# A two-layer sequence model on one core: the local attention stage written out step by step, with two VectorE operations replaced

## The edit

The loops are gone from the local stage: every engine's steps are written out, and each wait compares with a constant. Stand-in operations disappear: on GpSimd a 1-element `hold_p` add ahead of each rotation, on VectorE a `memset` in the layernorm, on TensorE a one-column `claim` matmul, and on ScalarE the copy of the input tile into `xs`, whose transpose now reads `xa`. On VectorE the norm floor takes a tensor of constants in place of an immediate number, and the layernorm's normalising product takes `rstd` as a broadcast tensor in place of a pointer scalar.

```diff
-        def looped(eng, step, begin):
-            stages(step, begin)
-            with eng.Fori(0, DEPTH - 1) as l:
-                in_layer(eng, step, l)
-                for k in range(BODY + 6, BODY + NT):
-                    step(*across(l, k))
-            in_layer(eng, step, DEPTH - 1)
-            for k in range(BODY + 6, BODY + NT):
-                step(*across(DEPTH - 1, k, NT))
+        FIRST, LAST, ALL = -6, 4, DEPTH * NT
+        def tiles(k):
+            return [Tile(k + d) if 0 <= k + d < ALL else None for d in range(FIRST, LAST + 1)]
+        def unrolled(step, begin):
+            for k in range(begin, ALL - FIRST):
+                step(*tiles(k))
...
-                        pe.wait_ge(xs_copied, p3.N + 1)
-                        pe.transpose(small_ps[:, 0:P], xs[:, p3.s, :], consts.ident[:]).then_inc(xst_psum, 1)
+                        pe.wait_ge(ffn_added, p3.M + 1)
+                        pe.transpose(small_ps[:, 0:P], xa[:, p3.s, p3.j + 1, :], consts.ident[:]).then_inc(xst_psum, 1)
...
                         pe.wait_ge(mask_ready, p1.N + 1)
-                        claim(sim_ps)
                         similarities(p1, lower)
...
-                    if p3:
-                        act.wait_ge(ffn_added, p3.M + 1)
-                        act.copy(xs[:, p3.s, :], xa[:, p3.s, p3.j + 1, :]).then_inc(xs_copied, 1)
...
-                def hold(t, done, other_roped, other):
+                def normed_ready(t, done, other_roped, other):
                     pool.wait_ge(other_roped, other)
                     pool.wait_ge(done, t.N + 1)
-                    pool.tensor_tensor(hold_p[:], consts.zero[:], consts.zero[:], ALU.add)
...
-                    dve.tensor_scalar(sums[:, which, t.s, :], sums[:, which, t.s, :], NORM_FLOOR ** 2, None, ALU.max).then_inc(floor, 1)
+                    dve.tensor_tensor(sums[:, which, t.s, :], sums[:, which, t.s, :], consts.norm_floor[:], ALU.max).then_inc(floor, 1)
...
                         dve.wait_ge(stats_done, 4 * m3.M + 4)
-                        dve.memset(hold[:], 0.0)
...
-                                dve.tensor_scalar(xn[:, s, half * 64:(half + 1) * 64], src, mean_var[:, s, 0:1], rstd[:, s:s + 1],
-                                                  ALU.subtract, ALU.mult).then_inc(xn_done, 1)
+                                dve.scalar_tensor_tensor(xn[:, s, half * 64:(half + 1) * 64], src, mean_var[:, s, 0:1],
+                                                         rstd[:, s:s + 1].to_broadcast([P, 64]), ALU.subtract, ALU.mult).then_inc(xn_done, 1)
...
-                looped(dve, step, -3)
+                unrolled(step, -3)
```

More of the change, by code:

```diff
@@ L918, in local_stage @@
         tables = st.sbuf("tables", [P, 4, TILES, HEAD_DIM])
-        xs = st.sbuf("xs", [P, 2, DIM])
         xs_t = st.sbuf("xs_t", [P, 2, P + 1])
@@ L926, in local_stage @@
         roped = st.sbuf("roped", [P, 2, 2, INNER])
-        hold_p = st.sbuf("hold_p", [P, 1])
         turned = st.sbuf("turned", [P, INNER])
@@ L936, in local_stage @@
         o_t = st.sbuf("o_t", [P, 2, PAIRS, P])
-        zero_b = st.sbuf("zero_b", [P, 1], BF16)
         stats = st.sbuf("stats", [P, 2, 2, 6])
@@ L942, in local_stage @@
         rstd = st.sbuf("rstd", [P, 2])
-        hold = st.sbuf("hold", [P, 1])
         xn = st.sbuf("xn", [P, 2, DIM])
@@ L948, in local_stage @@
         (tables_done,
-         xs_copied, xst_psum, xst_hist, xst_ready, k_psum, q_psum, k_sq, q_sq, k_sum, q_sum, k_floor, q_floor,
+         xst_psum, xst_hist, xst_ready, k_psum, q_psum, k_sq, q_sq, k_sum, q_sum, k_floor, q_floor,
          k_ln, q_ln, k_rnorm, q_rnorm, k_normed, q_normed, k_cos, q_cos, k_sin, q_sin, k_roped, q_roped,
@@ L953, in local_stage @@
             "tables_done "
-            "xs_copied xst_psum xst_hist xst_ready k_psum q_psum k_sq q_sq k_sum q_sum k_floor q_floor "
+            "xst_psum xst_hist xst_ready k_psum q_psum k_sq q_sq k_sum q_sum k_floor q_floor "
             "k_ln q_ln k_rnorm q_rnorm k_normed q_normed k_cos q_cos k_sin q_sin k_roped q_roped "
@@ L976, in local_stage, with __init__ @@
         class Tile:
[L979 to L1002, removed]
+            def __init__(self, n):
+                self.N, self.M, self.s, self.odd = n, n // 2, n % 2, n % 2 == 1
+                self.l, self.at = n // NT, n % NT
+                self.j = self.at // 2
+        FIRST, LAST, ALL = -6, 4, DEPTH * NT
+        def tiles(k):
+            return [Tile(k + d) if 0 <= k + d < ALL else None for d in range(FIRST, LAST + 1)]
         def pair(t):
             return t if t and t.odd else None
[L1008 to L1017, removed]
-        def looped(eng, step, begin):
-            stages(step, begin)
-            with eng.Fori(0, DEPTH - 1) as l:
-                in_layer(eng, step, l)
-                for k in range(BODY + 6, BODY + NT):
-                    step(*across(l, k))
-            in_layer(eng, step, DEPTH - 1)
-            for k in range(BODY + 6, BODY + NT):
-                step(*across(DEPTH - 1, k, NT))
+        def unrolled(step, begin):
+            for k in range(begin, ALL - FIRST):
+                step(*tiles(k))
         with nc.Block() as block:
@@ L1054, in _ @@
                     if n >= 2:
[L1055 to L1058, removed]
+                        keep_values(Tile(n))
+                    move_values(Tile(n))
+                for l in range(DEPTH - 1):
+                    keep_values(Tile(l * NT + 7))
                     sp.wait_ge(tables_done, TILES * l + TILES)
                     front.load_scales(sp, l + 1)
[L1061 to L1065, removed]
+                    move_values(Tile(l * NT + 7))
+                    for n in range(8, 14):
+                        both(Tile(l * NT + n))
+                    keep_values(Tile(l * NT + 14))
                     sp.wait_ge(q_psum, NT * l + NT)
@@ L1069, in _ @@
                     front.load_part(sp, l + 1, 1, wk_loaded)
-                    move_values(Tile(l, 0, 14))
-                    both(Tile(l, 0, 15))
+                    move_values(Tile(l * NT + 14))
+                    both(Tile(l * NT + 15))
                     sp.wait_ge(v_psum, 2 * NT * l + 2 * NT)
                     front.load_part(sp, l + 1, 2, wv_loaded)
-                    both(Tile(l, 0, 16))
-                    both(Tile(l, 0, 17))
-                    keep_values(Tile(l, 0, 18))
+                    both(Tile(l * NT + 16))
+                    both(Tile(l * NT + 17))
+                    keep_values(Tile(l * NT + 18))
                     sp.wait_ge(wo_psum, NT * l + NT)
                     front.load_output(sp, l + 1)
[L1079 to L1082, removed]
+                    move_values(Tile(l * NT + 18))
+                    both(Tile(l * NT + 19))
+                    both(Tile(l * NT + 20))
+                    keep_values(Tile(l * NT + 21))
                     sp.wait_ge(xnt_ready, TILES * l + TILES)
                     front.load_norm(sp, l + 1)
-                    move_values(Tile(l, 0, 21))
-                    keep_values(Tile(l, 0, 22))
+                    move_values(Tile(l * NT + 21))
+                    keep_values(Tile(l * NT + 22))
                     sp.wait_ge(hid_done, 3 * TILES * l + 3 * TILES)
                     front.load_up_bias(sp, l + 1)
-                    move_values(Tile(l, 0, 22))
+                    move_values(Tile(l * NT + 22))
                     sp.wait_ge(up_psum, 2 * TILES * l + 2 * TILES)
@@ L1094, in _ @@
                 for n in range(7, NT):
-                    both(Tile(DEPTH - 1, 0, n))
+                    both(Tile((DEPTH - 1) * NT + n))
             @block.tensor
@@ L1106, in project @@
                 def project(t, part, dst, loaded, done):
-                    if t.at % NT == 0:
+                    if t.at == 0:
                         pe.wait_ge(loaded, 16 * t.l + 16)
@@ L1140, in turn_probs @@
                     mm.then_inc(pt_psum, 1)
-                def claim(dst):
-                    pe.matmul(dst[:, 0:1], consts.ident_b[:], zero_b[:], start=False, stop=False, skip_group_check=True)
                 def mix(t, pairs):
@@ L1293, in step @@
                             pe.wait_ge(v_ready, 2 * p1.N + 2)
-                        if m5.at % NT == 1:
+                        if m5.at == 1:
                             pe.wait_ge(ffn_loaded, FFN_LOADS * m5.l + FFN_LOADS)
@@ L1306, in step @@
                         up((0, 1), up_psum)
-                looped(pe, step, -3)
+                unrolled(step, -3)
             @block.scalar
@@ L1327, in value @@
                     act.wait_ge(v_psum, 2 * t.N + e + 1)
-                    if t.l is not 0 or t.at >= 2:
+                    if t.N >= 2:
                         act.wait_ge(v_kept[t.s], KEEPS * t.M)
@@ L1374, in step @@
                             act.wait_ge(q_normed, p2.N + 1)
-                        row = 0 if p1.at % NT < 2 else 1
+                        row = 0 if p1.at < 2 else 1
```

(25 more changed lines are left out.)

## The computation

```python
# 16 heads of 64, window 32, inner width 1024
a, s = jnp.split(x, 2, -1)                 # shift_tokens: second half one row later
q, k, v = jnp.split(concat([a, shift(s)]) @ Wqkv, 3, -1)
l2norm = lambda t: t / jnp.maximum(jnp.linalg.norm(t, axis=-1, keepdims=True), 1e-12)
q, k = l2norm(q) * q_scale, l2norm(k) * k_scale
q = q * cos * scale + rotate_half(q) * sin * scale
k = k * cos / scale + rotate_half(k) * sin / scale
x = x + local_attention(q, k, v) @ Wo      # each window of 32 sees itself and the one before
xs = shift_tokens(x)
mu = xs.mean(-1, keepdims=True); var = ((xs - mu) ** 2).mean(-1, keepdims=True)
hg = ((xs - mu) / jnp.sqrt(var + 1e-5) * ln_g + ln_b) @ W1 + b1
a, gate = jnp.split(hg, 2, -1)
x = x + a * gelu(gate) @ W2 + b2           # inner width 341
```

## The kernel as it stood

| | before |
|---|---|
| median of 3 runs | 2066.25 us |
| the profiled execution's own time | 2068.33 us |
| its span | 2065.8 us |
| TensorE busy | 1812.2 us (88%), 26421 matmuls |
| VectorE busy | 1749.7 us (85%), 2495 instructions |
| ScalarE busy | 1352.0 us (65%) |
| GpSimd busy | 1206.8 us (58%) |
| window 292 to 2010 us (most of the local stage): TensorE, VectorE busy | 1627.4 us, 1510.8 us |
| mean granted TensorE clock | 0.954 of full speed |

### Its profile

One profiled execution on the slowest core, in us unless ns is written; L12 is line 12 of the kernel. 1 busy time (PEld: TensorE's weight loads), 2 busy tenths in 40 slices (PEclk: granted clock), 3 DMA queues, 4 the chain that ended last, 5 costly groups with the idle time before them and its releaser, 6 DMA issues. The chain is left out here.

```text
span 2065.8 us, 64555 instructions
## 1 busy us (share of the span) xinstructions
PE 1812.2 (88%) x26421; PEld 1318.3 (64%) x26421; DVE 1749.7 (85%) x2495; ACT 1352.0 (65%) x2231; POOL 1206.8 (58%) x997
## 2 busy tenths in 40 slices
PE   3166779999999999998999998999998999999994
PEld 2144546677766667675777775777676777676773
DVE  7986578889898798987989897899897899989884
ACT  3032457677776677776777776777775777777763
POOL 2224377666666566665666675666665666666641
PEclk7588989999999999999999999999999999999998
DMA  0002013223222223222223222223222222322220
GB/s 27 11 0 85 1 49 75 55 61 82 74 70 66 57 61 83 64 74 65 57 60 92 67 65 61 62 62 83 72 63 62 62 76 73 73 68 59 61 61 21
DMA packets 95157, 124.79 MB, mean 60 GB/s; under 512 B 27916, under 2 KB 42192, under 8 KB 94928
## 3 DMA queue, kind: packets, MB, share of 16 engines
q1 hardware_dynamic: 94928, 121.55, 23.4%
HBM read 20.03 MB, written 1.05 MB: 10 GB/s over the span
## 5 line engine op out<-in xcount | busy, mean ns | idle before, releaser
L1436 POOL TENSOR_TENSOR local_roped<-local_roped,local_turned 128x1024 f32<-128x1024 f32 x192 | 453.1, 2360 | 136.1 <-DVE local_roped L1497 121.5
L1429 POOL TENSOR_TENSOR local_turned<-local_normed,local_tables 128x512 f32<-128x512 f32 x384 | 502.2, 1324 | 0.0
L1110 PE MATMUL psum<-front_wqkv,local_xs_t 128*128 128x512 f32 x768 | 383.1, 623 | 20.4 <-issue 16.5
L1425 POOL TENSOR_TENSOR local_hold_p<-all_zero 128x1 f32<-128x1 f32 x192 | 117.5, 612 | 479.4 <-DVE local_normed L1491 466.7
L1485 DVE TENSOR_REDUCE local_sums<-local_squares 128x16 f32<-128x1024 f32 x192 | 232.3, 1210 | 92.4 <-ACT local_squares L1316 92.3
L1491 DVE TENSOR_TENSOR local_normed<-psum,local_rnorm 128x1024 f32<-128x1024 f32 x192 | 229.1, 1193 | 81.4 <-ACT local_rnorm L1323 60.5
L1497 DVE TENSOR_TENSOR local_roped<-local_normed,local_tables 128x1024 f32<-128x1024 f32 x192 | 265.6, 1383 | 12.3 <-DVE local_normed L1491 4.2
L1110 PEld LDWEIGHTS psum<-front_wqkv,local_xs_t 128*128 128x128 f32 x768 | 142.4, 196 | 191.9 <-issue 139.0
L1150 PE MATMUL psum<-front_v_span,local_probs_t 128*32 128x128 f32 x6144 | 208.0, 276 | 31.3 <-DVE local_normed L1491 31.0
L1123 PEld LDWEIGHTS psum<-all_ident,local_roped 128*128 128x128 f32 x1536 | 173.5, 141 | 84.0 <-issue 74.7
L1316 ACT ACTIVATE local_squares<-psum 128x1024 f32<-128x1024 f32 x192 | 197.3, 1028 | 42.6 <-PE psum L1110 42.6
(11 more groups left out here) (208 smaller groups left out, 3243.2 us busy)
## 6 DMA issues: line engine op xcount, KB each, us to landing
front_v_span<-local_v_rows SPq DMA_DIRECT2D x576, 128.0 KB, 2.4
front_v_span<-local_v_rows SPq DMA_DIRECT2D x380, 64.0 KB, 2.0
front_wqkv<-in_L_ffn_Wqkv SPq DMA_DIRECT2D x18, 512.0 KB, 4.0
front_wo<-in_L_ffn_Wo SPq DMA_DIRECT2D x6, 512.0 KB, 5.3
front_w<-in_L_ffn_W SPq DMA_DIRECT2D x6, 341.0 KB
rwkv_xin<-in_L_attn_x SPq DMA_DIRECT2D x2, 512.0 KB, 4.3
all_rotary<-in_rotary SPq DMA_DIRECT2D x1, 1024.0 KB, 6.8
out<-final_y SPq DMA_DIRECT2D x2, 512.0 KB, 3.2
```

What stands on the lines that cost most here:

```text
L1110: mm = pe.matmul(dst[:, c:c + 512], xs_t[:, t.s, 0:P], wqkv[:, part * INNER + c:part * INNER + c + 512], start=True, stop=True)
L1429: pool.tensor_tensor(heads(turned[:])[:, :, half:half + HALF], heads(normed[:, which, t.s, :])[:, :, HALF - half:HEAD_DIM - half], tab[:, ...
L1436: pool.tensor_tensor(roped[:, which, t.s, :], roped[:, which, t.s, :], turned[:], ALU.add).then_inc(roped_done, 1)
```

## Forecast, written ahead of the run

The prediction took TensorE and VectorE to bound each other in the local stage, at 35.52 us a pair of tiles. Taking off 44 us for loop turns and 14 us for steady pairs gave 2066 - 44 - 14 = 2008 us, range 1972 to 2026.

## Measured

Change in run time: -2.4%.

The changed kernel takes 2018.32 us (median of 4 runs, 2013.32 to 2019.27); the kernel before takes 2066.76 us with the same number of runs (2065.49 to 2071.48). The ratio is 0.9757 with a 95% interval of 0.9734 to 0.9779: faster by 48 us. The profiled execution is the fastest of the four (2013.32 us), so the two traces differ by a little more, 2065.8 - 2011.4 = 54.4 us.

A forecast was written before the change was run, and what follows sets the result against it.

The forecast's parts named there:

- the loops' turns: Local stage: pairs of tiles where a loop body ends and the next begins run long; written out, 44 us go.
- a shorter steady pair: Local stage: dropping the stand-ins (GpSimd 0.19 us, claim about 0.1, memset 0.06) saves about 0.3 us a pair, 14 us over 47.
- the last pair of the loop, 36.90 us: Local stage, exit to the last block: a pair of 36.90 us, counted with the four turns in the 44 us that go.
- the slower pair late in each block: Local stage: a pair of about 36.7 us, placed where the next block's weights come into use, left in the forecast.
- the two new VectorE forms would wait for GpSimd as before: VectorE's floor and layernorm product: the replacements also have two SBUF inputs, so they wait for GpSimd as before.
- the way to 1970 us: If the new VectorE forms don't wait for GpSimd, the pair falls 1.1 us to TensorE's 34.4, ending near 1970 us; 20%.
- The way to 2141 us: Without the stand-in, GpSimd's sine product starts first; the cosine product waits 1.25 us in 95 steps, 119 us, ending at 2141.

## Afterwards

### Why the prediction was right, and where its steps were not

The prediction was 2008 us, between 1972 and 2026; measured were 2018.32. The direction and the range hold. The gain was 48 us where 58 were forecast: 44 for the loops' turns and 14 for a shorter steady pair. Between the two profiled executions it is 54.4 us: 39.5 of stalls on top of the steady pairs, 13.3 of shorter steady pairs, and 1.6 at the pipeline's start and end. The other 6 us lie in the three executions of the changed kernel that have no profile here and are 4 to 6 us above the profiled one; what they lost it in stays open.

- **The main cause is the loops, as forecast.** With the loops alone written out and everything else left as before, the kernel takes 2035.84 us against 2068.25, so 32 us of the 48 are theirs. Of the rest, 10 to 11 us come back with GpSimd's stand-in add alone put back; the last 5 or so no run pins to one edit. In the trace of before, the four pairs of tiles in which the engines branch back over a block take 45.2 to 46.9 us where a steady one takes 35.54; at the first, TensorE stands 3.9 us and VectorE 5.3 us with nothing to wait for but their next instruction (on issue). In the changed kernel the same pairs take 36.15 to 36.75 us. What an engine does in the turn, fetching instructions or other work, was not separated.
- **The term for the turns was too large: 44 us forecast, 39.5 measured between the traces.** The forecast took the whole excess of five pairs, the four turns and the loop's exit, as the loop's. These five lost 37.8 us and keep 6.0, and the reason lies underneath. At the end of each of the first five blocks ScalarE waits 1.8 to 2.6 us for a DMA that SyncE issued behind the next block's weights, which costs the pair 0.9 to 1.5 us; moving that DMA ahead of the weights brought four of the five pairs back to 35.23 to 35.35 us and the kernel to 2007.63 us. (The first two of these pairs also hold a stop of TensorE on issue; in the first, VectorE was 0.76 us late before that stop.) Outside the five pairs little changed: 7.0 us of excess before and 5.3 after, since written-out code has stalls of its own on issue, 2.03 us at the longest.
- **That the last pair of the loop, 36.90 us, was an exit cost was wrong.** It is the same late DMA: ScalarE waited 2.43 us for it there, and the pair stayed long (36.30 us) when the loop went.
- **That the slower pair late in each block came from the next block's weights was wrong too.** TensorE's timeline of before shows 0.80 to 1.61 us of issue there, in the middle of the similarities, once in each pass of the loop's body and at the same matmul. The excess of these five pairs, 0.87 to 1.67 us, is the length of that stop. With the code written out, such stops stand at other places.
- **The steady pair was forecast to lose 0.3 us and lost 0.31.** The forecast added 0.19 us for GpSimd's stand-in add, 0.1 for the `claim` matmul on TensorE and 0.06 for the `memset`. The sum is right partly by luck, as one term was too small and two too large: with the stand-in add alone put back, 0.29 us come back and the kernel takes 2029.78 us. It acts on both rotations, and not on that of k alone. The `claim` matmul and the `memset` bring next to nothing: 0.02 us is left for them, for ScalarE's copy and for the new VectorE forms.
- **That the two new VectorE forms would wait for GpSimd as before was right.** VectorE's norm floor takes 1.03 or 1.04 us in the steady stretch for 0.17 us of work with a tensor of constants, and 1.04 us with the immediate put back; with both old forms back the kernel takes 2019.64 us, the same. So the way to 1970 us, with TensorE as the only limit, didn't open. The evidence was in the trace of before: the cosine product, also with two inputs in SBUF, took 1.74 us there behind GpSimd's sine product, against 1.23 us where it ran free. What it would be worth if the floor didn't wait was not tried.
- **The way to 2141 us did not come about either.** It supposed that without the stand-in GpSimd's sine product would start first and hold up VectorE's cosine product in each step. Without the stand-in GpSimd's sine product does not get ahead of the cosine product; it begins 0.07 us after that of q and waits, and takes 3.52 us for two where it took 2.50, about the time in which the stand-in had waited; q's cosine product keeps its 1.23 us.

### What to carry to other kernels

Before costing a loop, list the spacing of one instruction that comes once per iteration over the whole trace: a turn that costs time shows as a step in it, and its price is what is above a steady interval, less whatever else falls into the same interval and hides under it (here 6.0 of 43.8 us in five pairs). Where a small operation ends each time as another engine's instruction ends, a new form may wait just as the old one did: here the floor took 1.04 us with one SBUF input and with two. What shortened it was to let the other engine finish earlier, by leaving out one stand-in instruction (0.29 us a pair). In a queue that issues in order, put the small transfer that an engine waits for ahead of the large one that has a step's time to spare: here that took the wait from 2.55 to 0.76 us and the kernel from 2018.32 to 2007.63 us.

### What was not expected of the hardware

Written-out code stalls on issue, and mostly at fixed places. In the changed kernel and in the three made from it (the old VectorE forms put back, the stand-in put back, the copy of the values' history moved ahead of the weight loads), the first long stop of TensorE comes ahead of the last 14 matmuls of the same row of similarities (at 673.05 us in the changed kernel, 675.56, 676.49 and 674.38 in the others), for 2.03, 2.01, 1.79 and 1.17 us: the place is the program's, the length is not. Two later ones, 1.12 and 1.18 us in the changed kernel, recur at the same matmuls in all four as well. The changed kernel's windows of 1 us around the first (start and end us, length, busy us and instruction counts of TensorE, its weight loads, VectorE, ScalarE and GpSimd, then the granted clock, the DMA engines' share and GB/s):

```profile
...
669.00:670.00 1.00, 1.00 (x11) 1.00 (x11) 1.00 (x2) 0.43 (x3) 0.92 (x2) 1.00 0.97 280
670.00:671.00 1.00, 1.00 (x54) 0.74 (x53) 1.00 (x1) 0.94 (x3) 1.00 (x1) 1.00 0.78 162
671.00:672.00 1.00, 0.03 (x2) 0.00 (x0) 0.97 (x3) 0.50 (x1) 1.00 (x1) 1.00 0.01 0
672.00:673.00 1.00, 0.00 (x0) 0.00 (x0) 0.96 (x6) 0.00 (x0) 0.77 (x2) 1.00 0.00 0
...
```

The DMA engines are 97% and 78% busy just before TensorE runs dry, while the granted clock stays at 1.00. One packet of the instruction queue falls into the few us around or ahead of each of the kernel's three longest stalls of this kind, but with 209 packets in 2011 us one falls into most stretches of 10 us. It may be that a block of instructions came late through busy DMA engines; that is a guess from the times, and no run here tests it. "Runtime: NRT & Kernel Launch" in the Trainium skill, section "Instruction fetch mechanics", puts a block at 16 KiB; 3.42 MB in 209 packets, 16.4 KB each, agrees.
